# Another place for three of the four q and k projections in a pipelined attention step

## What was changed

In TensorE's list of a step, chunk 0 goes ahead of `both(0)`, and chunk 2 ahead of `both(3)`, directly behind the embedding of the step's first tile. Chunks 1 and 3 keep their places. The lists of the other engines are not changed.

```diff
                 def both(u):
                     key_scores(o, u)
                     row_scores(*((o, NK - LATER + u) if u < LATER else (m, u - LATER)))
+                project_qk(i, 0)
                 both(0)
-                project_qk(i, 0)
                 both(1)
                 project_qk(i, 1)
                 both(2)
                 embedding(tile_at(s, 0))
+                project_qk(i, 2)
                 both(3)
-                project_qk(i, 2)
                 both(4)
                 project_qk(i, 3)
                 both(5)
```

## The computation

```python
def _L0_attn_ref(x, W_q, W_k, W_v, W_o):      # x: 64 x 197 x 192, 12 heads of 16
    Q = _rope(x @ W_q.T, cos, sin)
    K = _rope(x @ W_k.T, cos, sin)
    V = x @ W_v.T
    scores = einsum('bthd,bshd->bhts', Qh, Kh) / sqrt(16)
    scores = where(mask, -inf, scores)
    out = einsum('bhts,bshd->bthd', softmax(scores), Vh)
    return out @ W_o.T
# _L1_attn_ref: the same without _rope
h = h + _L0_attn_ref(_layernorm(h), ...)
h = h + _L0_ffn_ref(_layernorm(h), ...)
h = h + _L1_attn_ref(_layernorm(h), ...)
h = h + _L1_ffn_ref(_layernorm(h), ...)
```

## Baseline

| | before |
|---|---|
| time, median of 3 | 3262.37 us |
| the profiled execution, its own time | 3258.57 us |
| its span | 3256.7 us |
| PE busy | 2888.9 us, 89% |
| PEld busy | 2580.8 us, 79% |
| DVE busy | 1934.0 us, 59% |
| ACT busy | 1320.6 us, 41% |
| POOL busy | 936.8 us, 29% |
| mean granted TensorE clock | 0.934 |

### Its profile

How to read it: one execution, slowest core, us unless ns; L and a number is a source line. 1 busy time by engine, 2 the same in 40 slices (tenths; PEclk the granted TensorE clock), 3 DMA queues, 4 the chain that set the end, 5 groups by cost and what they waited for, 6 DMA issues and landing times. The chain is left out here.

```text
span 3256.7 us, 73793 instructions
## 1 busy us (share of the span) xinstructions
PE 2888.9 (89%) x27030; PEld 2580.8 (79%) x27030; DVE 1934.0 (59%) x4983; ACT 1320.6 (41%) x2996; POOL 936.8 (29%) x1645
## 2 busy tenths in 40 slices
PE   4899999999999968499999569998999999599999
PEld 4788878888888767499999457777777777499999
DVE  3777767777677557533333256776777776444443
ACT  1344444444444511133333135555555555233333
POOL 4433333333333247400000334433343443000000
PEclk8999999999999955599999779999999999899999
DMA  4666667666676453212112167776777776211111
GB/s 128 150 161 156 159 143 158 161 153 161 145 157 145 95 168 115 89 52 59 54 56 60 53 125 150 153 155 145 156 157 155 145 153 139 74 39 50 51 51 36
DMA packets 323505, 383.31 MB, mean 118 GB/s; under 512 B 57346, under 2 KB 293282, under 8 KB 310914
## 3 DMA queue, kind: packets, MB, share of 16 engines
q1 hardware_dynamic: 308738, 358.08, 47.4%
q0 software_dynamic: 9472, 19.38, 2.3%
q10 hardware_dynamic: 4992, 1.82, 0.3%
HBM read 247.55 MB, written 129.76 MB: 116 GB/s over the span
## 5 line engine op out<-in xcount | busy, mean ns | idle before, releaser
L642 DVE TENSOR_REDUCE a_mx<-a_ps_b 128x2 f32<-128x394 f32 (+1 forms) x1024 | 577.1, 564 | 228.0 <-PE a_ps_b L730 212.7
L452 ACT ACTIVATE a_probs<-a_ps_c 128x394 f32<-128x394 f32 (+1 forms) x1024 | 513.9, 507 | 317.9 <-PE a_ps_c L730 317.1
L770 PE MATMUL a_ps_work<-a_xs,a_wqk 128*96 128x394 f32 x1280 | 309.2, 373 | 80.4 <-DVE a_rest L624 43.9
L725 PE MATMUL a_ps_b<-a_KT,a_QT 96*128 96x197 bf16 (+1 forms) x3072 | 357.9, 226 | 20.4 <-DMA a_KT<-scratch 12.9
L725 PE MATMUL a_ps_c<-a_QT,a_KT 99*128 99x197 bf16 (+1 forms) x3072 | 361.6, 227 | 4.3 <-DMA a_QT<-a_mT 2.9
L770 PEld LDWEIGHTS a_ps_work<-a_xs,a_wqk 128*96 128x96 f32 x1280 | 201.8, 170 | 142.2 <-DVE a_rest L624 71.0
L730 PE MATMUL a_ps_b<-a_mask_q,a_ident_b 128*128 128x256 bf16 (+1 forms) x1024 | 303.1, 296 | 0.0
L730 PE MATMUL a_ps_c<-a_mask_k,a_ident_b 128*128 128x256 bf16 (+1 forms) x1024 | 300.8, 294 | 0.0
L725 PEld LDWEIGHTS a_ps_b<-a_KT,a_QT 96*128 96x128 bf16 (+1 forms) x3072 | 246.9, 108 | 54.2 <-DMA a_KT<-scratch 15.2
L725 PEld LDWEIGHTS a_ps_c<-a_QT,a_KT 99*128 99x128 bf16 (+1 forms) x3072 | 205.1, 107 | 85.1 <-issue 48.1
L394 POOL TENSOR_TENSOR a_parts<-a_rest,a_parts 96x788 bf16<-96x788 f32 x128 | 201.4, 1574 | 222.3 <-ACT a_parts L476 222.2
(11 more groups left out here) (182 smaller groups left out, 5558.2 us busy)
## 6 DMA issues: line engine op xcount, KB each, us to landing
scratch<-a_parts SPq DMA_DIRECT2D x384, 147.8 KB, 4.9
a_QT<-scratch SPq DMA_DIRECT2D x384, 147.8 KB
a_KT<-scratch SPq DMA_DIRECT2D x384, 147.8 KB
a_patches<-in_patches SPq DMA_DIRECT2D x99, 480.0 KB, 4.9
h_attn<-a_y SPq DMA_DIRECT2D x128, 96.0 KB
e_x<-sorted_x SPq DMA_DIRECT2D x37, 288.0 KB, 2.8
sorted_y<-e_y SPq DMA_DIRECT2D x37, 288.0 KB, 2.2
f_h<-h_attn SPq DMA_DIRECT2D x33, 288.0 KB, 3.0
```

The lines of the kernel that those rows point to most:

```text
L452: nc.scalar.activation(dst[:, heads[0]:heads[0] + n], ps_c[k % 2][0:size, 0:n * width].rearrange("p (h q) -> p h q", h=n), ACT.Exp, scale= ...
L642: nc.vector.tensor_reduce(mx[0:size, g, t, heads[0]:heads[0] + n], ps_b[k % 2][0:size, 0:n * width].rearrange("p (h q) -> p h q", h=n), AX ...
L725: mm(bank[0:l1 - l0, n * width:(n + 1) * width], left[0:depth, hd, at + l0:at + l1], right[0:depth, hd, at + r0:at + r1], start=(n == 0), ...
L770: last = mm(ps_work[0:KC, 0:G], wqk[:, ws, c * KC:(c + 1) * KC].bitcast(F32R), xs[:, x, at:at + G].bitcast(F32R), start=(n == 0), stop=(n ...
```

## On the chip

Slower: a run takes 1.9% more time than it did.

The changed kernel takes 3320.19 us (median of three runs, 3317.18 to 3321.73) against 3262.37 us; the ratio is 1.0189, with a 95% interval of 1.0166 to 1.0212. It is slower by 57.8 us. The forecast was 3312 us, and its sum before a deduction for slack 56 us. The title speaks of three chunks; the diff moves two of the four, chunks 0 and 2.

The account below looks back on a forecast made before the run. TensorE, busy nearly all the time in the 32 steps of each attention phase, was taken to bound the kernel. Terms of 32, 21 and 3 us gave +56 us, called +50 for slack: 3312 us, range 3280 to 3338 us.

Parts of the forecast that it names:

- deduction for slack: Whole kernel: slack later in a step may take some of the stops, so the +56 us sum was called +50.
- two stops grow by one reduce each: First attention phase, rotations of chunks 0 and 2: each stop grows 0.5 us over 32 steps, 32 us.
- chunk 3 comes 0.65 us late: Second attention phase: chunk 2 waits for chunk 1's readers, then exp, cast and subtract delay chunk 3; 21 us.
- The fourth tile: Three steps of each phase: a fourth tile's copies lose the cover of `both(0)`, 3 us in all.
- The other side: Both phases: two bank pairs hide the readers; with half the 28 and 43.9 us waits gone, near 3226 us; faster 0.07.

## Afterwards

### Why the prediction was right

**The cause.** The loss of 57.8 us comes from the order of the readers, not from the place of the projections. The change moved two q and k chunks ahead of a pair of score banks on TensorE, but VectorE and ScalarE still served those scores first. They idled until the scores came, and then read the chunk late, while TensorE stopped before the next chunk, which needs the same bank. TensorE's wait for these readers grew by 35.1 us in the first attention phase and by 19.1 us in the second. With TensorE's new order kept and both readers' lists turned to match, the same instructions take 3211.9 us: 108 us less than the change, and 49 us less than the kernel before. In the first phase, where VectorE alone reads the chunks, its list alone is enough: with it turned and ScalarE's left, the phase took 1122.7 us, against 1196.5 us in the changed kernel and 1155.9 us before.

**The first phase: two stops grow by one reduce each, 0.5 us, 32 us in all.** The prediction let the rotation wait for the moved score bank and then for the reduce ahead of it. This was right in kind and a little small. In one step (33 us long before) the stops went from 0.38 to 1.01 us and from 0.49 to 0.98 us, and TensorE's wait for the rotation grew by 35.1 us over the phase. For the second stop 0.5 us was exact. The first grew by 0.63 us: the rotation pays the whole reduce (0.58 us) and the handover to it, and nothing went off for latency, as the prediction had it. The phase lost 40.6 us; 2.8 us of that are the tile copies, and 2.6 us more busy time of TensorE.

**The second phase: chunk 3 comes 0.65 us late, 21 us.** The prediction had chunk 3 wait for an exponential, the cast of chunk 2 and the subtract behind it. This was right. From chunk 1 to chunk 3 the step took 4.77 us before (2301.43 - 2296.66) and 5.42 us after (2322.01 - 2316.59), 0.65 us more; the phase lost 19.9 us. Chunk 1 stayed where it was: a stop of 0.60 us before and after, and with chunk 0 alone moved the phase grew by only 0.9 us. With VectorE's list alone reordered, TensorE's wait stayed at 61.1 us against 63.0 us; with both it fell to 18.6 us. The prediction's chain leaves out VectorE's reduce there. In the step read, that reduce, which also stands ahead of the subtract, ended within 0.01 us of ScalarE's cast (2321.29 and 2321.30), so the two held chunk 2 alike.

**The fourth tile, 3 us.** In three steps of each phase chunk 0 now comes sooner behind the copies of a fourth tile. This was right and a little small: TensorE's wait for the tile copies before chunk 0 grew from 1.0 to 3.8 us and from 2.6 to 4.5 us, 4.7 us in all.

**The deduction for slack, 6 us.** The prediction took 6 us off its sum because slack later in a step might take some of the stops. This was the step that failed: next to nothing took any of it. The waits for the readers grew by 54.2 us (35.1 + 19.1), and 57.8 us were lost. TensorE is busy for 1047.66 of 1155.9 us in the first phase, and of its other waits only small ones shrank, that for the reduces the most: from 3.4 to 2.3 us there and from 4.1 to 3.0 us in the second phase. Its next largest wait that repeats, that of the value projection for the residual sum, was 12.3 us before and 12.3 us after (22.1 and 22.2 us in the second phase): it moved along with the late start instead of shrinking. Without the deduction the sum, 56 us, is within 2 us of the difference of the medians. That is closer than its terms are: between the two profiled executions 61.6 us were lost, 40.6 of them in the first phase, for which the sum had 32 us and a part of the 3 us.

**The other side: two pairs of banks hide the readers.** The prediction gave a faster kernel 7 in 100. It fails only because of the lists: once the readers serve the chunks first, the wait for the rotation is 3.1 us instead of 28.3, and the first phase is 31.0 us shorter than before the change.

The Trainium skill, "Perfetto Trace Analysis", section "Optimization Strategy", says that the same gap repeating on the engine that should be saturated can mean too few buffers; its section "Optimizing Tensor Performance" asks that matmul groups rotate through PSUM banks so that the reading of one overlaps the next. The trace agrees with the pattern: one bank for four chunks, and the same gap in every step. But here the gap went from 63.4 to 3.1 us in the first phase with the single bank kept, by the order of the lists alone.

### What to carry to other kernels

When work is moved in the list of one engine, look at what its readers do just before it in their own lists. A reader takes its list in order, so a chunk that is moved ahead of another product is read no sooner than that product, unless the reader's list is turned too. To cost such a move, take the start of the read: the end of the last thing ahead of it in the reader's list, plus its own length; and where two engines read in turn, do this for both, since the later of them holds the chunk. Here VectorE's list turned alone took 1.9 us off the 63.0 us of waits in the second phase, both lists together 44.4 us.

### What the runs showed of the hardware

Doubling the length of TensorE's short stops did not cost clock to speak of: in the first phase, stops of about 1 us twice per step left the granted clock at 0.97, against 0.98 with stops of about 0.4 us and 0.97 with almost none, that is, nearly always at the upper of its two levels, 2.4 GHz. In the second phase it was 0.94 or 0.95 in each of the six kernels, whatever the stops. So what the longer stops cost is nearly their added length: 35.1 us more of them in the first phase, and 40.6 us lost with all other terms.

Stops that went away altogether gave back more than their length. With both readers' lists turned, the first phase had 57 waits for the rotation fewer (4 against 61) and 25.2 us less of them, and took 31.0 us less; TensorE's busy time fell by 9.1 us with the same instructions.
